# Audio tower on eight cores: layer norms from one sum and ScalarE's accumulated squares, maxima negated by ScalarE, pair 1's first products behind pair 0's turned rows

## Chip, cores, metric

One Trainium2 chip; the program runs on all 8 cores at once, each core with 8 of the 64 sequences and no exchange between cores. The metric is the device time of the slowest core in microseconds (us). Engines: TensorE (PE), VectorE (DVE), ScalarE (ACT), GpSimd (POOL), SyncE (SP), which issues the DMAs.

## The reference

The input is 64 sequences of 375 tokens, 64 features. The steps, cut to what matters:

```python
# token net: 2 tanh layers, |core|*out*out, 2 tanh layers, 15-tap convolution with stride 2 -> 188 tokens
h = tok(x)
# attention 0: 32 heads of 2, RMS norm on q and k, causal softmax
h = h + attn0(layernorm(h))
# mixture of 16 experts, top 2, then a layer norm with gamma and beta
h = h + moe(layernorm(h))
# attention 1: 8 heads of 8, layer norm on q and k, each row keeps its 56 largest scores
_, top_idx = jax.lax.top_k(attn, k_val)          # k_val = int(188 * 0.3) = 56
h = h + attn1(layernorm(h))
# ffn: only the 93 tokens with the largest router weight of each sequence get gelu MLP * weight, plus x
h = h + ffn(layernorm(h))
```

`_layernorm(x)` is `(x - mean) / sqrt(var + eps)` over the 64 features.

## The kernel before

Each core works on 4 pairs of sequences. Tiles hold 94 partitions (half of the 188 tokens) times 4 rows (half, sequence) of 64 features. For the experts and all behind them pair 0 is split in two halves, one for each sequence, so that stages there count n = 0, 1 (the sequences of pair 0) and 2, 3, 4 (pairs 1, 2, 3): "half norm" is one of two rows, "full norm" one of four.

Each engine has its own program. After a fixed start (pair 0's first products, pair 1's dense steps, constants) each engine follows a list written out by hand: `PE_ORDER`, `ACT_ORDER`, `POOL_ORDER`, `DVE_ORDER` (lines 213 to 300), whose entries name a stage, a pair and a step. `tok:i.e` is step e of pair i's token net and first products (0 the transposes, 1 to 3 the dense products, 4 `tok3`, 5 the convolution, 12 `hn0T`, 13 queries and keys); `rows:i.f` turns the split queries and keys (`zq`, `zk`) of attention 0; `a:i.n` is attention 0; `x:n.e` an expert; `score`, `exps`, `un`, `kept`, `val` are attention 1; `nt` is norm a, `h1` holds norm c, `mx` norms d and f, `bn` norm r. Engines wait on each other by semaphores (`wait_ge`).

The choice of the 56 largest scores is VectorE's: for each pair 8 chunks of 3 tiles of 128 x 188, each with 7 MATCH_REPLACE8 (line 1956) and 6 MAX8 (line 1951), 39 selection steps a chunk, 312 a pair, 1248 in all, behind a first MAX8 of each tile (line 1936). They are independent of most other work and serve as fill: `fill()` in VectorE's program takes the next number of the list `FILLS` (line 307) and issues so many of them, before each entry of the list and at most waits between dependent instructions. So `FILLS` decides which steps run while VectorE would wait. Step `max:i.k` makes the first maxima, and `exps` on ScalarE uses them negated (`nmax`, line 1939 on VectorE) as bias of Exp; `un:i.k` (line 1359) follows a chunk's last selection step, then `kept` on GpSimd, then `val` on TensorE.

A norm is `centre()` (lines 1674 to 1692): BATCH_NORM_STATS2 for each row, BATCH_NORM_AGGREGATE for each row, a centring operation; meanwhile ScalarE takes mean and variance from `mv` and makes Ln, Exp with -0.5 and a Square (lines 1416 to 1420), the inverse root and its square; `newton_round` (1667, 1670) does one round of correction. In the chip's ScalarE the functions sit in tables: Tanh and Ln need different ones, and an ACT_TABLE_LOAD stands before the first use of the other.

Of pair 0 VectorE splits the queries (`first_queries`, line 1730) and ScalarE and GpSimd the keys (`first_keys`, 1234 and 1490); in ScalarE's order the keys stand behind pair 1's tok:1.3. VectorE sets all constants first (lines 1601 to 1659).

Of the kernel before, what the change touches and what calls it, by code (L numbers as in the profile page):

```python
# [16 lines left out]
ALU = mybir.AluOpType  # L17
# [30 lines left out]
COUNT = {x: {"b": HD0, "g": HD1}.get(x, 1) for x in EPS}  # L48
# [92 lines left out]
def ln_steps(x):  # L141
    return [f"{x}_st", f"{x}_mv", f"{x}_cen"] + newton(x)
# [17 lines left out]
ACT_ROOT = ["log", "root", "square"]  # L160
# [28 lines left out]
ACT_EXPS = [f"e{k}" for k in range(CHUNKS)]  # L189
DVE_SCORE = [f"m{k}{x}" for k in range(CHUNKS) for x in ("t0", "t1", "t2", "n")]  # L190
# [33 lines left out]
x:2.5 x:2.6 tok:3.3 x:2.7 tok:3.4 x:2.8 tok:3.5 x:2.9 x:2.10 x:2.11 x:2.12 x:2.13 tok:3.12 x:2.14 tok:3.13 x:2.15
v1:0 a:2.0 x:2.17 a:2.1 val:0.2 moeT:2 a:2.2 a:2.3 val:0.3 a:2.4 a:2.5 val:0.4 a:2.6 a:2.7 val:0.5 a:2.8 a:2.9
hn2T:2 val:0.6 a:2.10 qk1:2 a:2.11 a:2.12 a:2.13 a:2.14 a:2.15 val:0.7 a:2.16 a:2.17 val:0.8 y0T:3 val:0.9 yn0T:3
val:0.10 proj0:3 val:0.11 rows:3.0 val:0.12 heads:1 hn1T:3 rows:3.1 val:0.13 score:1.0 score:1.1 rows:3.2 score:1.2
score:1.3 score:1.4 score:1.5 rows:3.3 score:1.6 rows:3.4 score:1.7 rows:3.5 val:0.14 rows:3.6 rows:3.7 val:0.15
# [1892 lines left out]
```

## Time and profile before

| | |
|---|---|
| median of 3 runs | 700.69 us (700.02 to 700.72) |
| profiled execution | 702.35 us, span of its slowest core 700.8 us |
| spans of the 8 cores | 691.9 to 700.8 us |
| VectorE busy | 544.8 us, 78% |
| TensorE busy (matmuls) | 464.5 us, 66% |
| ScalarE busy | 404.4 us, 58% |
| GpSimd busy | 159.0 us, 23% |
| DMA | 5.18 MB in all, most of it in the first 20 us |

The span is that of core 5, from its first to its last instruction; the execution's time is a little longer than the span. Busy shares are averages over stretches with different limits, so the stretches have to be looked at one by one.

### The profile page before, as it was taken

What the parts mean: (1) busy time and instruction counts of PE and PEld (TensorE: products, weight loads), DVE (VectorE), ACT (ScalarE), POOL (GpSimd) and SP (SyncE); (2) the same over time, 40 slices, a digit from 0 to 9 for tenths busy, and PEclk for the clock granted to TensorE, in tenths of its full rate; (3) what the DMA queues carried; (4) which work ended last, traced back from release to release, by engine and by line L of the source; (5) the groups of instructions that cost most, each with busy time, mean ns of one, the idle gap of its engine ahead of it and who ended that gap; (6) DMA issues with size and microseconds to landing.
All of it is one profiled execution on the core that took longest, in us unless ns stands there. A gap on an engine that the chain in (4) does not pass through costs nothing.

```text
span 700.8 us, 14663 instructions; the slowest of 8 cores (691.9 to 700.8 us)
## 1 busy us (share of the span) xinstructions
PE 464.5 (66%) x3707; PEld 275.3 (39%) x3707; DVE 544.8 (78%) x2672; ACT 404.4 (58%) x990; POOL 159.0 (23%) x188
## 2 busy tenths in 40 slices
PE   3578887889755989856798963985354455223245
PEld 1345455645443445544344642533232333112122
DVE  6441323354889999979999999999999999999823
ACT  2246858666993788889376896665483313311112
POOL 5000015330221640412262220470301000101100
PEclk9999789875855999965698995797755555555555
DMA  6000000000000000000000000000000000000000
GB/s 198 23 0 2 2 2 1 2 1 2 1 2 1 2 2 2 3 0 2 1 1 2 3 1 2 0 1 1 1 0 2 0 6 12 0 0 2 1 0 5
DMA packets 1758, 5.18 MB, mean 7 GB/s; under 512 B 162, under 2 KB 1038, under 8 KB 1548
## 3 DMA queue, kind: packets, MB, share of 16 engines
q1 hardware_dynamic: 1676, 4.25, 2.0%
q8 instruction: 31, 0.51, 0.3%
q14 instruction: 51, 0.42, 0.2%
HBM read 3.86 MB, written 0.39 MB: 6 GB/s over the span
## 4 chain that ended last, share of the span: by engine, by line
PE 30%; DVE 26%; issue 20%; ACT 19%; POOL 3%; DMA 1%; DVEq 1%; ACTq 0%; POOLq 0%; SPq 0%
DVE w_s L1956 9%; DVE m L1951 6%; PE ps_s L735 3%; PE ps_s L847 3%; PE ps_y L763 2%; ACT e_s L1352 2%; PE ps_s L744 2%; PE ps_y L864 2%; ACT w_s L1359 2%; ACT w_s L1344 2%; POOL hp L1526 1%; PE ps_vx L1023 1%; ACT w_s L1341 1%; ACT hrg L1290 1%; POOL e_s L1531 1%
## 5 line engine op out<-in xcount | busy, mean ns | idle before, releaser
L1956 DVE MATCH_REPLACE8 w_s<-m,w_s 128x188 f32<-128x188 f32 x672 | 221.7, 341 | 0.2 <-issue 0.2
L1951 DVE MAX8 m<-w_s 128x8 f32<-128x188 f32 x576 | 171.4, 344 | 0.0
L1531 POOL TENSOR_TENSOR e_s<-e_s,w_s 128x564 f32<-128x564 f32 x32 | 44.1, 1379 | 230.3 <-ACT w_s L1359 230.2
L1009 PE MATMUL ps_u<-pack_tok,e_s 128*128 128x128 f32 x64 | 23.9, 374 | 88.2 <-POOL e_s L1531 72.0
L1526 POOL TENSOR_TENSOR hp<-hrg 128x376 f32<-128x376 f32 (+1 forms) x80 | 65.8, 837 | 59.6 <-ACT hrg L1292 53.0
L1254 ACT ACTIVATE e<-ps_s 128x752 f32<-128x752 f32 x64 | 51.2, 801 | 29.4 <-PE ps_y L767 21.3
L847 PE MATMUL ps_s<-hn1T,pack_up 128*128 128x376 f32 (+1 forms) x160 | 62.6, 481 | 6.8 <-ACT hrg L1292 4.4
L1359 ACT ACTIVATE w_s<-w_s,nmax 128x188 f32<-128x188 f32 x96 | 36.6, 448 | 49.6 <-DVE w_s L1956 49.4
L1367 ACT COPY pt<-ps_u 128x380 f32<-128x380 f32 x64 | 30.6, 478 | 44.0 <-PE ps_u L1011 43.4
L1956 DVE MATCH_VALUE_LOAD w_s<-m,w_s 128x8 f32 x672 | 54.7, 81 | 0.4 <-ACT e_s L1352 0.4
L1290 ACT ACTIVATE hrg<-ps_s,pack_down 128x376 f32<-128x376 f32 (+1 forms) x80 | 41.6, 520 | 18.6 <-PE ps_s L848 14.2
L1009 PEld LDWEIGHTS ps_u<-pack_tok,e_s 128*128 128x128 f32 x64 | 9.2, 145 | 99.9 <-issue 98.2
L735 PE MATMUL ps_s<-hidden_keys,ident_b 128*128 128x496 bf16 x128 | 45.4, 442 | 2.1 <-ACT e L1255 1.9
L1023 PE MATMUL ps_vx<-pt,vp 128*32 128x188 f32 (+2 forms) x384 | 38.9, 357 | 10.9 <-ACT pt L1367 10.8
L1023 PEld LDWEIGHTS ps_vx<-pt,vp 128*32 128x32 f32 x384 | 31.1, 142 | 20.6 <-issue 17.9
L1352 ACT ACTIVATE e_s<-w_s,nmax 128x188 f32<-128x188 f32 x96 | 35.9, 446 | 4.0 <-PE ps_u L1011 3.8
L847 PEld LDWEIGHTS ps_s<-hn1T,pack_up 128*128 128x128 f32 x160 | 27.6, 207 | 25.5 <-issue 23.6
L864 PE MATMUL ps_y<-hp,pack_down 128*64 128x376 f32 (+1 forms) x160 | 29.2, 440 | 8.3 <-POOL hp L1526 8.1
L763 PE MATMUL ps_y<-e,vp 128*32 128x188 f32 x448 | 34.0, 381 | 1.1 <-ACT e L1255 1.1
L1936 DVE MAX8 m<-w_s 128x8 f32<-128x188 f32 x96 | 27.7, 344 | 8.8 <-ACT w_s L1344 8.5
L744 PEld LDWEIGHTS ps_s<-qT,kT 15*128 15x128 bf16 x512 | 20.4, 102 | 33.8 <-issue 33.6
L1292 ACT COPY hrg<-ps_s 128x376 f32<-128x376 f32 (+1 forms) x80 | 32.7, 409 | 0.0
(349 smaller groups left out, 978.1 us busy)
## 6 DMA issues: line engine op xcount, KB each, us to landing
pack_up<-in_up SPq DMA_DIRECT2D x1, 1160.5 KB, 12.5
x_in<-in_x SPq DMA_DIRECT2D x4, 187.5 KB
pack_attn<-in_attn SPq DMA_DIRECT2D x1, 666.5 KB, 9.9
pack_down<-in_down SPq DMA_DIRECT2D x1, 585.5 KB, 13.6
out<-x_in SPq DMA_DIRECT2D x4, 94.0 KB
pack_tok<-in_tok SPq DMA_DIRECT2D x1, 322.0 KB, 4.2
pack_taps<-in_taps SPq DMA_DIRECT2D x1, 275.4 KB
hsum<-in_rows SPq DMA_DIRECT2D x1, 2.5 KB
```

Of the source, the lines that this page charges most:

```text
L735: pe.matmul(ps_s[n % 2][:, b, 0:2 * UNIT], ident_b[:], hidden_keys[:].unsqueeze(1).broadcast_to([P, 2, UNIT]), start=True, stop=False, ski ...
L763: pe.matmul(o[32 * c:32 * c + 32, T * u:T * u + T], vp0[0][:, u, w], e0[:, n % 2, c, 0:T], start=(m == 0), stop=False, skip_group_check=True)
L847: pe.matmul(bank(e % 2)[:, c], w1e[:, e, :], hn1T_room[:, c], start=True, stop=True)
L1023: last = pe.matmul(ps_v[32 * g:32 * g + 32, T * u + n0:T * u + n1], vp1[m][:, u, 32 * h:32 * h + 32], pt[m][:, at:at + n1 - n0], start=(j ...
L1254: act.activation(dst[:, :, :, 0:T], src[:, :, :, 0:T], ACT.Exp)
L1290: act.activation(hr[:, e % RING, c], bank(e % 2)[:, c], ACT.Relu, bias=b1e[:, e:e + 1])\
L1352: last = act.activation(e_s[:, k, t, :], w_s[:, k, t, :], ACT.Exp, bias=nmax[:, k, t:t + 1])
L1359: last = act.activation(w_s[:, k, t, :], w_s[:, k, t, :], ACT.Exp, bias=nmax[:, k, t:t + 1])
L1526: pool.tensor_tensor(hp[:, e % RING, c], hr[:, e % RING, c], hg[:, e % RING, c], ALU.mult).then_inc(*pool_f.step(f"hp{e}"))
L1531: pool.tensor_tensor(e_s[:, k], e_s[:, k], w_s[:, k], ALU.subtract).then_inc(*pool_t.step(f"kept{k}"))
L1951: dve.max(m8[:, k, t, :], w_s[:, k, t, :]).then_inc(*dve_t.step(f"k{k}r{r}m{t}"))
L1956: dve.match_replace(w_s[:, k, t, :], m8[:, k, t, :], w_s[:, k, t, :], NEG)\
```

## The change

What it does: (1) every layer norm over 64 features takes one sum of all rows on VectorE (`tensor_reduce`), centres with it, and ScalarE squares the centred rows one by one with an accumulator; so its chain starts behind the centring and not beside it. (2) The first maxima are negated by ScalarE. (3) A one-element Tanh at the start and a one-element Ln behind each pair's last Tanh. (4) `tok3` adds its bias by one matmul of 384 columns ahead of the three products, for pair 0 in a bank of its own (`ps_y`) and before x3 is there. (5) Constants: GpSimd clears `z1`, `vp1`, `pt`; VectorE makes those of attention 1 and the experts later (`lc`), and those of attention 0 while it waits for norm b. (6) Pair 0's keys stand between pair 1's dense steps, `tok:1.4` and the convolution `tok:1.5` behind turned rows, v0 of pair 0 ahead of its queries and keys. (7) All four lists and `FILLS` are written anew. Last fill before pair 3's end: 249 steps instead of 256. Selection steps behind a norm's centring (for norm d behind the operation that follows it): c2 2 to 10, a3 4 to 6, d2 7 to 6, f2 1 to 10, c3 2 to 0, r0 1 to 6, d3 0 to 5, f3 2 to 8, c4 3 to 20, r1 1 to 10, d4 0 to 9, f4 6 to 6, r2 2 to 6. In the new list pair 0's 312 steps are used up at `h1:3`.

```diff
-COUNT = {x: {"b": HD0, "g": HD1}.get(x, 1) for x in EPS}
+COUNT = {x: {"b": HD0, "g": HD1}.get(x, D) for x in EPS}
...
 def ln_steps(x):
-    return [f"{x}_st", f"{x}_mv", f"{x}_cen"] + newton(x)
+    return [f"{x}_sum", f"{x}_cen"] + newton(x)
...
-ACT_EXPS = [f"e{k}" for k in range(CHUNKS)]
-DVE_SCORE = [f"m{k}{x}" for k in range(CHUNKS) for x in ("t0", "t1", "t2", "n")]
+ACT_EXPS = [f"{x}{k}" for k in range(CHUNKS) for x in "ne"]
+DVE_SCORE = [f"m{k}{x}" for k in range(CHUNKS) for x in ("t0", "t1", "t2")]
...
 PE_ORDER = """
-rows:0.0 x:0.16 x:1.16 x:2.16 x:3.16 x:4.16 tok:1.4 rows:0.1 rows:0.2 rows:0.3 tok:1.5 rows:0.4 rows:0.5 a:0.0
...
+x:4.16 x:0.16 x:1.16 x:3.16 x:2.16 tok:0.0 tok:0.1 tok:0.2 tok:0.3 tok:0.4 tok:0.5 tok:0.12 v0:0 tok:0.13 tok:1.0
+tok:1.1 tok:1.2 tok:1.3 rows:0.0 rows:0.1 rows:0.2 rows:0.3 tok:1.4 rows:0.4 rows:0.5 a:0.0 a:0.1 rows:0.6 rows:0.7
+a:0.2 tok:1.5 a:0.3 a:0.4 a:0.5 a:0.6 tok:1.12 a:0.7 a:0.8 tok:1.13 a:0.9 a:0.10 y0T:0 tok:2.0 a:0.11 tok:2.1 yn0T:0
...
 ACT_ORDER = """
...
+tok:0.0 tok:0.1 tok:0.2 tok:0.3 tok:0.4 tok:0.5 ra:0 tok:0.12 tok:0.13 rb:0 tok:1.0 v0:0 tok:1.1 keys0:0.0 tok:1.2
+keys0:0.1 keys0:0.2 tok:1.3 rows:0.0 rows:0.2 tok:1.4 rows:0.4 a:0.0 a:0.1 rows:0.6 a:0.2 tok:1.5 a:0.3 ra:1 a:0.4
...
+rg:2 val:0.7 a:2.13 a:2.14 val:0.8 a:2.15 parts1:1.0 y0T:3 val:0.9 parts:3.1 val:0.10 parts1:1.1 val:0.11 yn0T:3
+un:0.7 parts:3.2 parts1:1.2 val:0.12 rows:3.0 rc:3 rows:3.1 val:0.13 heads:1 rows:3.2 val:0.14 score:1.0 score:1.1
...
 DVE_ORDER = """
-nt:1 sc:1 yn:0 h1:0 lg:0 G:0 yn:1 h1:1 nt:2 lg:1 G:1 mx:0 nh:0 fq:0 sc:2 mx:1 max:0.0 max:0.1 max:0.2 nh:1 max:0.3
...
+nt:0 sc:0 lc:0.0 fk:0 lc:0.1 lc:0.2 frow:0.1 frow:0.3 frow:0.5 frow:0.7 nt:1 yn:0 sc:1 h1:0 lg:0 G:0 yn:1 h1:1 nt:2
...
-CORE_SCALED = 6
+CORE_SCALED = 4
 POOL_CONSTANTS = 7
-DVE_CONSTANTS = 44
+POOL_CLEARED = 12
+FIRST_CONSTANTS = 24
+DVE_CONSTANTS = 39
...
             def first_tok3(i):
...
-                pe.wait_ge(*act_a.of("x3", i))
+                else:
+                    pe.wait_ge(*act_a.of("x3", i))
+                o = (ps_x if i else ps_y)[0:XT, 0:3 * P].rearrange("p (j c) -> p j c", j=3)
+                pe.matmul(o, ones[BIAS_ROW:BIAS_ROW + 1, 0:XT], tok_brow.unsqueeze(1).broadcast_to([1, 3, P]),
+                          start=True, stop=False, skip_group_check=True)
+                if i == 0:
+                    pe.wait_ge(*act_a.of("x3", 0))
                 for j in range(3):
-                    o = ps_x[0:XT, P * j:P * j + P]
-                    pe.matmul(o, x3[:, XT * j:XT * j + XT], tok_w[:, 3, :], start=True, stop=False)
-                    last = pe.matmul(o, ones[BIAS_ROW:BIAS_ROW + 1, 0:XT], tok_brow, start=False, stop=True)
+                    last = pe.matmul(o[:, j], x3[:, XT * j:XT * j + XT], tok_w[:, 3, :], start=False, stop=j == 2,
+                                     skip_group_check=True)
...
         @block.scalar
         def _(act):
+            act.wait_ge(zeroed, 1)
+            act.activation(spark[:, 1:2], spark[:, 0:1], ACT.Tanh)
             act.wait_ge(loaded["tok"], 16)
...
                 act.wait_ge(*pe_a.of("tok3", i))
-                act.activation(x4[:].rearrange("p j c -> p (j c)"), ps_x[0:XT, 0:3 * P], ACT.Tanh).then_inc(*act_a.step("x4"))
+                act.activation(x4[:].rearrange("p j c -> p (j c)"), (ps_x if i else ps_y)[0:XT, 0:3 * P], ACT.Tanh).then_inc(*act_a.step("x4"))
+                act.activation(spark[:, 1:2], spark[:, 0:1], ACT.Ln)
...
             def exps1(i, k):
 
-                act.wait_ge(*dve_s.of(f"m{k}n", i))
+                act.wait_ge(*dve_s.of(f"m{k}t2", i))
+                act.activation(nmax[:, k, :], m8[:, k, :, 0], ACT.Copy, scale=-1.0).then_inc(*act_s.step(f"n{k}"))
+                act.wait_ge(*act_s.of(f"n{k}", i))
...
             def norm_root(tag, n, done, rows):
 
-                act.wait_ge(*done.of(f"{tag}_mv", n))
-                root(mv[:, rows, 1], lnt[:, 0, rows], lnt[:, 1, rows], tag, n)
+                steps = act_root[tag]
+                act.wait_ge(*done.of(f"{tag}_cen", n))
+                for m in range(rows.start, rows.stop):
+                    last = act.activation(squared[:, m, :], cen[:, m, :], ACT.Square, accum_out=lnt[:, 1, m:m + 1])
+                last.then_inc(*steps.step("sum"))
+                act.wait_ge(*steps.of("sum", n))
+                root(lnt[:, 1, rows], lnt[:, 2, rows], lnt[:, 3, rows], tag, n)
...
+            pool.memset(z1[:].rearrange("p k n h s d -> p (k n h s d)").bitcast(F32), 0.0).then_inc(const_pool, 1)
+            for m in range(2):
+                pool.memset(vp1[m][:], 0.0).then_inc(const_pool, 1)
+                pool.memset(pt[m][:], 0.0).then_inc(const_pool, 1)
...
             def centre(src, tag, i, steps, between=None, rows=slice(0, 4)):
 
-                for n in range(rows.start, rows.stop):
-                    last = dve.bn_stats(stats[:, n, :], src[:, n, :])
-                last.then_inc(*steps.step(f"{tag}_st"))
-                fill()
-                dve.wait_ge(*steps.of(f"{tag}_st", i))
-                for n in range(rows.start, rows.stop):
-                    last = dve.bn_aggr(mv[:, n, :], stats[:, n, :])
-                last.then_inc(*steps.step(f"{tag}_mv"))
-                fill()
-                dve.wait_ge(*steps.of(f"{tag}_mv", i))
-                dve.scalar_tensor_tensor(cen[:, rows], over(mv[:, rows, 0]), -1.0, src[:, rows], ALU.mult, ALU.add)\
+                dve.tensor_reduce(lnt[:, 0, rows], src[:, rows], AX_X, ALU.add).then_inc(*steps.step(f"{tag}_sum"))
+                fill()
+                dve.wait_ge(*steps.of(f"{tag}_sum", i))
+                dve.scalar_tensor_tensor(cen[:, rows], over(lnt[:, 0, rows]), -1.0 / D, src[:, rows], ALU.mult, ALU.add)\
                    .then_inc(*steps.step(f"{tag}_cen"))
...
                     dve.max(m8[:, k, t, :], w_s[:, k, t, :]).then_inc(*dve_s.step(f"m{k}t{t}"))
-                fill()
-                dve.wait_ge(*dve_s.of(f"m{k}t2", i))
-                dve.tensor_scalar(nmax[:, k, :], m8[:, k, :, 0], -1.0, None, ALU.mult).then_inc(*dve_s.step(f"m{k}n"))
```

`later_constants` (`lc`) is the code that VectorE ran at its start, cut in three: five small memsets behind the ones that GpSimd made (`lc:0.0`), the gains and biases of attention 1 (`lc:0.1`), the split of the experts' second bias (`lc:0.2`).

## Rows read from the trace of the kernel before

**Rows 1.** Stretches: from:to, us, busy us PE, PEld, DVE, ACT, POOL, PEclk, DMA, GB/s.

```profile
0.00:60.00 60.00, 36.13 (x192) 22.24 (x196) 28.00 (x87) 22.59 (x42) 11.43 (x17) 1.00 0.21 65
60.00:165.00 105.00, 90.35 (x858) 55.00 (x853) 35.03 (x147) 75.72 (x200) 27.33 (x47) 0.80 0.01 2
165.00:308.00 143.00, 113.39 (x1156) 68.58 (x1154) 126.52 (x644) 110.64 (x261) 41.77 (x48) 0.79 0.01 2
308.00:664.00 356.00, 207.47 (x1444) 120.31 (x1444) 345.90 (x1766) 187.69 (x472) 77.11 (x75) 0.66 0.01 2
```

**Rows 2.** Timeline of VectorE: start us, us, line, operation [idle before, releaser].

```profile
308.39 0.87 DVE L1936 MAX8 m<-w_s 128x8 f32<-128x188 f32 x3 [2.96 <-ACT w_s L1344]
```

**Rows 3.** VectorE's waits, 308 to 665 us: total us, times, longest.

```profile
DVE m L1936 <- ACT w_s L1344: 3.7, 4, 3.0
DVE lnt L1667 <- ACT lnt L1420: 2.8, 4, 1.0
```

**Rows 4.** Timeline of all engines, 0 to 34 us.

```profile
6.91 1.28 ACT L1144 ACT_TABLE_LOAD   x1 [6.91 <-PE ps_vx L618]
...
14.24 1.59 PE L628 MATMUL ps_vx<-hidden,pack_tok 128*128 128x375 f32 x2 [1.43 <-ACT hidden L1152]
15.93 0.58 ACT L1155 ACTIVATE hidden<-ps_vx,pack_tok 128x375 f32<-128x375 f32 x1 [1.83 <-PE ps_vx L628]
...
16.65 0.76 PE L638 MATMUL ps_vx<-pack_tok,hidden 128*125 128x128 f32 x2 [0.82 <-ACT hidden L1155]
...
21.09 0.49 ACT L1160 ACTIVATE x<-ps_vx 125x384 f32<-125x384 f32 x1 [4.59 <-PE ps_vx L639]
...
25.53 1.28 ACT L1416 ACT_TABLE_LOAD   x1 [1.35 <-DVE mv L1682]
...
26.82 0.30 ACT L1416 ACTIVATE lnt<-mv,eps 94x4 f32<-94x4 f32 x1
...
32.43 0.68 PE L674 MATMUL ps_y<-pack_attn,hn0T 128*60 128x128 f32 x2
```

**Rows 5.** Timeline of ScalarE: four small copies in a row.

```profile
35.53 0.53 ACT L1137 COPY vp<-ps_y 128x64 f32<-128x64 f32 x4
```

**Rows 6.** Timeline, pair 0's queries and keys to the first score matmul.

```profile
42.62 0.44 DVE L1745 CAST zq<-resc 94x128 bf16<-94x128 f32 x1
...
45.43 0.84 ACT L1240 CAST zk<-qk 94x768 bf16<-94x768 f32 x1
...
48.87 0.41 ACT L1244 CAST zk<-e 94x256 bf16<-94x256 f32 x1 [1.02 <-POOL e L1496]
...
51.80 1.99 PE L649 MATMUL ps_vx<-x,pack_taps 125*94 125x128 f32 x8
...
54.84 0.94 PE L735 MATMUL ps_s<-hidden_keys,ident_b 128*128 128x496 bf16 x2
```

**Rows 7.** Timeline of VectorE where selection steps fill the waits.

```profile
298.01 0.59 DVE L1677 BATCH_NORM_STATS2 stats<-h 94x6 f32<-94x64 f32 x4
298.52 0.33 DVE L1951 MAX8 m<-w_s 128x8 f32<-128x188 f32 x1
298.78 0.35 DVE L1682 BATCH_NORM_AGGREGATE mv<-stats 94x2 f32<-94x6 f32 x4
299.05 0.32 DVE L1951 MAX8 m<-w_s 128x8 f32<-128x188 f32 x1
...
173.69 0.41 DVE L1917 TENSOR_REDUCE n<-qk 94x32 f32<-94x256 f32 x1
174.02 0.08 DVE L1956 MATCH_VALUE_LOAD w_s<-m,w_s 128x8 f32 x1
...
309.47 0.87 DVE L1936 MAX8 m<-w_s 128x8 f32<-128x188 f32 x3
```

**Rows 8.** Timeline of VectorE, norm r of pair 3.

```profile
678.92 0.60 DVE L1677 BATCH_NORM_STATS2 stats<-h 94x6 f32<-94x64 f32 x4
...
681.09 0.16 DVE L1667 SCALAR_TENSOR_TENSOR lnt<-mv,lnt 94x4 f32<-94x4 f32 x1 [0.56 <-ACT lnt L1420]
```

More of the change, by code:

```diff
@@ L159 @@
 POOL_PARTS = ["rq1", "rk1", "rc1", "rq2", "rk2", "rc2"]
-ACT_ROOT = ["log", "root", "square"]
+ACT_ROOT = ["sum", "log", "root", "square"]
 ROOTS = "abcdfgr"
@@ L224 @@
[L224 to L228, printed above, removed]
@@ new lines @@
+qk1:2 a:2.10 a:2.11 a:2.12 val:0.7 a:2.13 a:2.14 val:0.8 a:2.15 val:0.9 a:2.16 a:2.17 y0T:3 val:0.10 val:0.11 yn0T:3
+val:0.12 proj0:3 rows:3.0 heads:1 rows:3.1 val:0.13 rows:3.2 hn1T:3 val:0.14 score:1.0 score:1.1 rows:3.3 val:0.15
+score:1.2 score:1.3 score:1.4 score:1.5 score:1.6 rows:3.4 rows:3.5 score:1.7 rows:3.6 rows:3.7 val:0.16 v0:3 y1T:0
+gate:3 yn1T:0 proj1:0 gT:3 x:3.0 x:3.1 v1:1 x:3.2 x:3.3 x:3.4 x:3.5 h3T:0 x:3.6 x:3.7 route:0 x:3.8 x:3.9 ffz0:0
+x:3.10 x:3.11 ffz1:0 x:3.12 x:3.13 ffo:0 x:3.14 x:3.15 ffT:0 a:3.0 a:3.1 x:3.17 val:1.0 moeT:3 a:3.2 a:3.3 a:3.4
@@ new lines @@
+score:1.6 exps:1.5 exps:1.6 rows:3.6 score:1.7 val:0.15 rows:3.7 un:1.0 exps:1.7 v0:3 y1T:0 hn1T:3 yn1T:0 gexp:3
+gT:3 rr:0 x:3.0 un:1.1 x:3.1 v1:1 x:3.2 x:3.3 x:3.4 x:3.5 h3T:0 x:3.6 x:3.7 un:1.2 route:0 x:3.8 x:3.9 gelu0:0
+x:3.10 x:3.11 gelu1:0 x:3.12 x:3.13 un:1.3 ffo:0 x:3.14 x:3.15 ffT:0 a:3.0 a:3.1 moec:3 val:1.0 a:3.2 rd:3 a:3.3
+a:3.4 un:1.4 a:3.5 rf:3 a:3.6 a:3.7 val:1.1 a:3.8 hn2T:3 a:3.9 a:3.10 a:3.11 a:3.12 val:1.2 un:1.5 rg:3 a:3.13
+a:3.14 val:1.3 a:3.15 val:1.4 y0T:4 parts1:2.0 val:1.5 parts1:2.1 val:1.6 yn0T:4 val:1.7 parts1:2.2 val:1.8 un:1.6
@@ new lines @@
+val:2.9 parts1:3.2 heads:3 un:2.5 score:3.0 score:3.1 score:3.2 exps:3.0 val:2.10 exps:3.1 score:3.3 val:2.11
+score:3.4 score:3.5 exps:3.2 exps:3.3 exps:3.4 exps:3.5 un:2.6 score:3.6 val:2.12 val:2.13 exps:3.6 un:2.7 score:3.7
+val:2.14 val:2.15 exps:3.7 v1:3 y1T:2 yn1T:2 rr:2 h3T:2 un:3.0 route:2 gelu0:2 gelu1:2 ffo:2 ffT:2 val:3.0 val:3.1
+un:3.1 val:3.2 val:3.3 un:3.2 val:3.4 val:3.5 un:3.3 val:3.6 val:3.7 un:3.4 val:3.8 val:3.9 un:3.5 val:3.10 val:3.11
+un:3.6 val:3.12 val:3.13 un:3.7 val:3.14 val:3.15 y1T:3 yn1T:3 rr:3 h3T:3 route:3 gelu0:3 gelu1:3 ffo:3 ffT:3
@@ L1691, in centre @@
                     fill()
-                newton_round(mv[:, rows, 1], lnt[:, 0, rows], lnt[:, 1, rows], tag, i, steps)
+                newton_round(lnt[:, 1, rows], lnt[:, 2, rows], lnt[:, 3, rows], tag, i, steps)
             def over(x, n=D):
@@ L1799, in projected @@
                 centre(h1, "c", n, dve_f, rows=rows)
-                dve.scalar_tensor_tensor(hn1[:, rows], cen[:, rows], ROOT_SCALE["c"], over(lnt[:, 0, rows]), ALU.mult, ALU.mult).then_inc(*dve_f.step("hn1"))
+                dve.scalar_tensor_tensor(hn1[:, rows], cen[:, rows], ROOT_SCALE["c"], over(lnt[:, 2, rows]), ALU.mult, ALU.mult).then_inc(*dve_f.step("hn1"))
             def gates(n):
@@ L1880, in mixed @@
                 dve.wait_ge(*dve_f.of("dg", n))
-                dve.scalar_tensor_tensor(mn[:, rows], mn[:, rows], ROOT_SCALE["d"], over(lnt[:, 0, rows]), ALU.mult, ALU.mult).then_inc(*dve_f.step("dn"))
+                dve.scalar_tensor_tensor(mn[:, rows], mn[:, rows], ROOT_SCALE["d"], over(lnt[:, 2, rows]), ALU.mult, ALU.mult).then_inc(*dve_f.step("dn"))
                 fill()
@@ L1890, in mixed @@
                 centre(h2, "f", n, dve_f, rows=rows)
-                dve.scalar_tensor_tensor(hn2[:, rows], cen[:, rows], ROOT_SCALE["f"], over(lnt[:, 0, rows]), ALU.mult, ALU.mult).then_inc(*dve_f.step("hn2"))
+                dve.scalar_tensor_tensor(hn2[:, rows], cen[:, rows], ROOT_SCALE["f"], over(lnt[:, 2, rows]), ALU.mult, ALU.mult).then_inc(*dve_f.step("hn2"))
             def norm_heads(n):
```

323 lines of the change are left out of this document (154 added, 169 removed), and 15 rows, old and new, of the table FILLS.

## The prediction

> **What bounds the kernel now.** I read the table of stretches first [rows 1], then VectorE's waits, then the timeline of the start, of the place where pair 1's scores arrive, and of the tail. The core does not have one limit. In the last long stretch, 308 to 664 us, VectorE is busy 345.9 of 356 us and nothing else is near that. From 0 to 60 us no engine is full: a chain of single steps runs there. From 60 to 308 us TensorE (90 of 105, then 113 of 143 us), ScalarE (76, then 111) and VectorE (35, then 127) share the load, and the chain of waits changes engine every few steps. From 664 us on it is a chain again, the tail of pair 3. So a microsecond of VectorE work is worth a microsecond from 308 us on, and less before; a microsecond of chain is worth one in the first 60 us and in the tail.
>
> Where the stretches meet shows in VectorE's waits. At 308.39 it stands idle 2.96 us until ScalarE has copied pair 1's first scores [rows 2]; all 312 selection steps of pair 0 are done by then. That point I call the meeting point. Behind it VectorE is idle 10 us in 356, 2.8 of them waiting on ScalarE's root of a norm [rows 3].
>
> **Part 1, the first 60 us.** Today's chain [rows 4]: weights, transposes; then ScalarE loads its table at 6.91 for 1.28 us. The added Tanh on a cleared cell puts that load ahead of the weights: it waits only for GpSimd's first memsets. Gain 1.28. Next, pair 0's fourth token product: six 128-column matmuls in turn, 16.65 to 21.0, between x3 (ready 16.51) and the Tanh at 21.09. The change sends the bias ahead as one matmul of 384 columns. Its price is not in the trace; the nearest row is 375 columns, 1.59 us, and the bounds are that and 0.38 for one pass of 128 columns. I take 1.6. It starts where tok2's product ends (15.83) while ScalarE's 0.58 us Tanh runs, so 0.8 us of it shows; three products of 0.72 remain. 5.26 us from tok2's end to the Tanh becomes 3.8: gain 1.4. Then the Ln on the cleared cell, queued right behind the Tanh, loads the other table while TensorE runs the convolution (1.99 us): the 1.28 us at 25.53 leaves the path. It needs that cover; without it nothing is gained, as the load still costs 1.28. VectorE's constants end at 24.3 today, level with h0, so this gain would be lost had they stayed. The change takes z1, vp1, pt and the late constants out of VectorE's start, five large memsets and some 15 small operations; GpSimd, busy 11 of the first 60 us [rows 1], does the large ones, in time if they end by 37 us.
>
> Against it: norm a's sum of squares moves to ScalarE. Ahead of the roots stand 0.6 and 0.4 us of VectorE today, statistics and aggregates [rows 8]. There will be a reduce (0.41), the centring (0.4) and four Squares with accumulator. No row shows such a Square. Lower bound: four copies of 64 columns in 0.53 us [rows 5]; upper: two activations of 0.2 to 0.3 us each, the small one in rows 4, for every Square: 4 x 0.4 = 1.6. I take 0.9, as the row nearest in shape is the copy and an extra read must be added. The step gets 0.8 us longer (0.4 to 1.5). Also the value product goes ahead of queries and keys on TensorE: two matmuls of 0.68 us by the row, less their overlap: 1.25 us on the path. Sum to queries and keys: -1.28 -1.4 -1.28 +0.8 +1.25 = -1.9 us.
>
> Then the larger part. Today ScalarE runs all of pair 1's dense steps before pair 0's keys: VectorE's queries are ready at 43.06, the keys' first copy starts at 45.43, the last ends 49.28, and the first score matmul stands at 54.84, behind 4.3 us of tok3 and 2 us of pair 1's convolution [rows 6]. After the change the keys start behind pair 1's second dense step. Walking it with today's durations: queries ready at 43.06 - 1.9 + 0.25 (five small memsets ahead of them) = 41.4; keys at 37.9, 40.7, 42.3, done 42.7; four turned rows by 44.8; tok3 with its one bias matmul 3.4 us; two rows 1.3; scores at 49.5. Gain 5.3 us against 54.84 (3 to 6).
>
> **Part 2, 60 to 308 us.** ScalarE gets four Squares in seven full norms, two in six half norms, eight negations (no row; near 0.2 to 0.3, the smallest activation): 7 x 0.9 + 6 x 0.45 + 8 x 0.2 = 10.6 us, on top of 186 us in 248. VectorE loses more than it could use. The table loads of pairs 1 to 3 only move from the root to behind the Tanh. TensorE saves about 0.9 us in each of three tok3. Of the 10.6 I count a third, ScalarE's share of what the three engines are busy there (186 of 204 + 162 + 186 us) [rows 1]: +3.5; of TensorE's 2.7 I count 1.7, as it is the fullest. The meeting point moves by -5.3 + 3.5 - 1.7 = -3.5 us. The granted clock of TensorE is 0.80 and 0.79 in these two stretches [rows 1], a mix of its two levels, 2.4 and 1.2 GHz; I leave it as it is. Ends: if none of it is on the path -7, if two thirds are 0. The new list gives VectorE no selection step between pair 2's proj and pair 1's first maxima; before, it had 16 there. It idles some 10 us, with work done earlier, so this costs only if pair 0's last step is late: un:0.7 now stands ahead of parts1 and heads:1 in ScalarE's queue.
>
> **Part 3, from the meeting point on.** A full norm's four statistics take 0.51 us of the VectorE stream (298.01 to 298.52), its four aggregates 0.27 (298.78 to 299.05), and a reduce of 256 elements takes 0.33 (173.69 to 174.02) [rows 7]. Saved 0.45 each; eight norms stand between 308 and 664 us (r0, d3, f3, c4, r1, d4, f4, r2): 3.6. A negation with its wait takes 0.21, from the end of the maxima at 309.26 [rows 2] to the next at 309.47; where steps fill the wait about half of that. I take 0.15 for each of 24: 3.6. Behind the norm's centring the lists now hold 5 to 20 selection steps of 0.3 us, where 1 to 3 stood: the longer root is covered, and most of the 2.8 us of waits too. I take 1.5 (bounds 3 and -3, as the new lists could open other waits). Sum -8.7.
>
> The Trainium skill (VectorE: DVE Perf Modes, section Rules for kernel authors) says to expect the slowest operation of VectorE from tensor_reduce on a hot path, and to restructure. By that the replacement should lose; the trace disagrees, 0.33 against 0.78 us. Had the reduce cost 1.2, the 3.6 us would be lost and not won. On the loads, the skill (ScalarE: Activation LUTs, section What ACT_TABLE_LOAD costs) adds a drain of about 1.38 us to each 1.28; the Ln behind the load at 25.53 starts at 26.82, so no drain shows. By the page two hidden loads would be worth 2.8 us more.
>
> **Part 4, the tail.** Norm r of pair 3 is bare: 678.92 to 681.09 today [rows 8]. +0.8 us as in part 1.
>
> **Sum.** -3.5 -8.7 +0.8 = -11.4, say -11. The profiled execution took 702.35 us with a span of 700.8 and 1.5 us around it; the runs have 700.69 as median. 702.35 - 11 = 691.3, 1.66 less in the runs: 690.
>
> **Rivals.** (a) Only one half pays: ScalarE's new work eats the front (-7 left, 693.5), or new idle time eats VectorE's (-5, 696). For it: ScalarE at 77% from 165 to 308 us with a third of the chain. Against: the new FILLS keep 249 selection steps for the very end, so nobody starves VectorE there. 0.25. (b) Both are larger: meeting point at -7, waits closed: -7 -10 = 682 to 687. 0.12. (c) Slower: each of 14 full and 6 half norms stands on the path with its longer root (0.8 and 0.5: 14.2 us), and heads:1 waits 2 us for un:0.7; less 5.3 of the front and 7.2 of trimming this gives +4, 704. It decides once the longer roots cost over 12.5 us, 0.65 for each norm. Against it: from 308 us on today's whole wait for these roots is 2.8 [rows 3], and before it TensorE has other work queued. 0.05. (d) The added Ln doesn't take the load off the path, because the set chosen for it lacks Exp or another load follows: -1.3 for pair 0 lost, +1.28 for each of four pairs: 6 us lost, 696; 0.03, inside (a)'s range.
>
> **Chances.** Forecast (687 to 693) 0.55, (a) with (d) 0.28, (b) 0.12, (c) 0.05. About 0.2% is what a measurement of this kernel can tell from no change. Faster 0.92, the same 0.03, slower 0.05. The range 683 to 697 takes in (a), most of (b).
>
> **What would show it.** No load beside x0 and none before norm a's Ln; first score matmul near 49.5 us; first maxima of pair 1 near 305; VectorE 7 us less busy from there to the last selection step; norm r of pair 3 about 3.0 us from start to last root. Wrong if four Squares take over 1.6 us, if idle time before norm roots grows behind the meeting point, or if TensorE's granted clock (0.66 there) moves.

## The result, and the profile after

The changed kernel takes 710.4 us (median of 4 runs, 706.8 to 713.6) against 700.7 before: ratio 1.014, 95% interval 1.0116 to 1.0163. It is 10 us slower where 11 us faster was forecast. Some executions of any of these kernels run slower, with one die at a lower granted clock; every ratio here leaves them out. The profiled execution took 713.6 us, with a span of 712.0 us on core 5.

Two lines of the page of the changed kernel, in tenths over 40 slices of the span:

```profile
DVE  5251223256999998759999799996999999999813
PEclk9998978895756999955598795578565555555555
```

The table of stretches of the changed kernel (columns as in [rows 1]):

```profile
0.00:60.00 60.00, 37.67 (x196) 21.45 (x196) 24.30 (x68) 25.28 (x55) 15.10 (x23) 1.00 0.22 65
60.00:165.00 105.00, 87.18 (x863) 53.49 (x859) 33.91 (x123) 81.15 (x241) 27.54 (x47) 0.84 0.01 2
165.00:308.00 143.00, 111.86 (x1157) 66.85 (x1151) 124.41 (x599) 117.34 (x311) 43.35 (x49) 0.80 0.01 2
308.00:664.00 356.00, 220.48 (x1413) 124.16 (x1411) 332.69 (x1635) 197.63 (x555) 74.97 (x74) 0.62 0.01 2
```

Against [rows 1]: from 308 to 664 us VectorE is busy 332.7 us, not 345.9, with 1635 operations, not 1766; 80 of these 131 are the trimmed ones (7 in each of 8 norms, 24 negations), the others came later. It stands idle 23 us where it stood idle 10. Over the whole span its busy time fell from 544.8 to 534.0 us, so the trimming took place. ScalarE's rose from 404.4 to 431.1. TensorE is busy 220.5 us with 1413 matmuls where it was busy 207.5 with 1444, at a granted clock of 0.62 against 0.66.

VectorE's waits of the changed kernel, 308 to 664 us (total us, times, longest):

```profile
DVE m L1952 <- ACT w_s L1359: 7.9, 14, 4.4
DVE lnt L1689 <- ACT lnt L1437: 3.8, 8, 0.6
DVE qk L1920 <- PE ps_vx L927: 3.5, 1, 3.5
DVE h L1983 <- PE ps_u L1076: 3.1, 1, 3.1
```

The wait for a norm's root is 3.8 us where [rows 3] had 2.8: by this view the longer roots are nearly free. The waits for scores (3.7 to 7.9), for the projection before the queries (3.5) and for pair 2's projected rows (3.1) grew. These are waits for what the chain brings, not for the norm.

Timeline of VectorE, first maxima of pairs 1, 2 and 3, changed kernel:

```profile
308.85 0.87 DVE L1952 MAX8 m<-w_s 128x8 f32<-128x188 f32 x3 [4.43 <-ACT w_s L1359]
...
430.09 0.86 DVE L1952 MAX8 m<-w_s 128x8 f32<-128x188 f32 x3
...
536.42 1.75 DVE L1952 MAX8 m<-w_s 128x8 f32<-128x188 f32 x6
```

The same for pairs 2 and 3 in the kernel before (pair 1 is [rows 2]):

```profile
414.05 0.85 DVE L1936 MAX8 m<-w_s 128x8 f32<-128x188 f32 x3
...
512.97 0.87 DVE L1936 MAX8 m<-w_s 128x8 f32<-128x188 f32 x3
```

Pair 2's scores come 16 us later, pair 3's 23 us later. VectorE does not stand idle in front of either, as it has picks to do until then; over the whole stretch it is idle 13 us more than before.

The start did what was forecast. Timeline of the changed kernel, from tok2's product over the bias ahead to the Tanh, and the first score matmul:

```profile
13.12 1.59 PE L632 MATMUL ps_vx<-hidden,pack_tok 128*128 128x375 f32 x2 [1.42 <-ACT hidden L1163]
14.64 1.64 PE L642 MATMUL ps_y<-hsum,ones 1*125 1x384 f32 x2
...
17.95 0.49 ACT L1171 ACTIVATE x<-ps_y 125x384 f32<-125x384 f32 x1 [2.57 <-PE ps_y L647]
...
49.45 1.03 PE L749 MATMUL ps_s<-hidden_keys,ident_b 128*128 128x496 bf16 x2
```

Norm r of pair 3 in the changed kernel, the bare one (compare [rows 8]):

```profile
689.16 0.41 DVE L1698 TENSOR_REDUCE lnt<-h 94x4 f32<-94x256 f32 x1
689.69 0.42 DVE L1701 SCALAR_TENSOR_TENSOR cen<-lnt,h 94x256 f32<-94x256 f32 x1
690.20 0.26 ACT L1444 ACTIVATE squared<-cen 94x64 f32<-94x64 f32 x1 [4.59 <-DVE cen L1701]
690.37 0.19 ACT L1444 ACTIVATION_READ_ACCUMULATOR squared<-cen 94x1 f32 x1
...
691.08 0.18 ACT L1444 ACTIVATION_READ_ACCUMULATOR squared<-cen 94x1 f32 x1
691.36 0.30 ACT L1433 ACTIVATE lnt<-lnt,eps 94x4 f32<-94x4 f32 x1
...
692.35 0.16 DVE L1689 SCALAR_TENSOR_TENSOR lnt<-lnt 94x4 f32<-94x4 f32 x1 [2.24 <-ACT lnt L1437]
```

From the first operation to Newton's first step: 3.19 us, against 681.09 - 678.92 = 2.17 in [rows 8]. Each bare norm is 1.02 us longer. Before, the root stood beside the centring; now it stands behind the centring and four Squares.

### The profile page after: what moved, and what is told of

Its sections match the earlier page's. It is cut to its first block, busy times and chain, and to the rows that moved or that the text cites. A ratio compares the mean times of both kernels' runs of the same rounds, so it can differ in the third digit from the quotient of the medians.

```text
span 712.0 us, 14664 instructions; the slowest of 8 cores (699.3 to 712.0 us)
## 1 busy us (share of the span) xinstructions
PE 477.5 (67%) x3691; PEld 277.1 (39%) x3691; DVE 534.0 (75%) x2498; ACT 431.1 (61%) x1187; POOL 163.5 (23%) x194
## 3 DMA queue, kind: packets, MB, share of 16 engines
q1 hardware_dynamic: 1676, 4.25, 2.0%
## 4 chain that ended last, share of the span: by engine, by line
PE 34%; ACT 23%; issue 20%; DVE 19%; POOL 2%; DMA 1%; ACTq 1%; DVEq 0%; POOLq 0%; SPq 0%
DVE w_s L1969 7%; DVE m L1964 5%; PE ps_s L749 4%; PE ps_s L866 3%; PE ps_y L777 3%; ACT squared L1444 2%; ACT e_s L1369 2%; PE ps_y L883 2%; PE ps_s L758 2%; ACT w_s L1359 2%; POOL hp L1544 2%; ACT w_s L1376 2%; PE ps_vx L1042 1%; ACT pt L1384 1%; ACT w_s L1356 1%
## 5 line engine op out<-in xcount | busy, mean ns | idle before, releaser
L1964 DVE MAX8 m<-w_s 128x8 f32<-128x188 f32 x576 | 168.9, 338 | 0.0
L866 PE MATMUL ps_s<-hn1T,pack_up 128*128 128x376 f32 (+1 forms) x160 | 67.4, 512 | 6.2 <-ACT hrg L1307 3.0
L1969 DVE MATCH_VALUE_LOAD w_s<-m,w_s 128x8 f32 x672 | 50.8, 76 | 1.6 <-ACT e_s L1369 0.8
L866 PEld LDWEIGHTS ps_s<-hn1T,pack_up 128*128 128x128 f32 x160 | 29.4, 220 | 27.0 <-issue 25.3
L883 PE MATMUL ps_y<-hp,pack_down 128*64 128x376 f32 (+1 forms) x160 | 31.5, 472 | 6.0 <-POOL hp L1544 5.6
L1952 DVE MAX8 m<-w_s 128x8 f32<-128x188 f32 x96 | 27.5, 343 | 10.0 <-ACT w_s L1359 9.8
## 6 DMA issues: line engine op xcount, KB each, us to landing
pack_attn<-in_attn SPq DMA_DIRECT2D x1, 666.5 KB, 11.3
```

The costliest lines, as they stand in the source:

```text
L866: pe.matmul(bank(e % 2)[:, c], w1e[:, e, :], hn1T_room[:, c], start=True, stop=True)
L883: pe.matmul(ps_y[r:r + D, c], w2e[:, e, :], hp[:, e % RING, c], start=(e == 1), stop=(e >= E - 2), skip_group_check=True).then_inc(*pe_f.s ...
L1964: dve.max(m8[:, k, t, :], w_s[:, k, t, :]).then_inc(*dve_t.step(f"k{k}r{r}m{t}"))
L1969: dve.match_replace(w_s[:, k, t, :], m8[:, k, t, :], w_s[:, k, t, :], NEG)\
```

## The experiments

Three things were changed together: the start (early table loads, the bias ahead, keys and constants in another order), the arithmetic (sums and Squares; the negation), and the lists with the picks' places. "Picks" are selection steps. Where a norm or a maximum has a slot fewer or more than the list was made for, its picks go to the slot before.

### Start, lists and arithmetic apart

e2 is the changed kernel with both pieces of arithmetic undone and the old lists behind the start:

```diff
-                dve.tensor_reduce(lnt[:, 0, rows], src[:, rows], AX_X, ALU.add).then_inc(*steps.step(f"{tag}_sum"))
+                for n in range(rows.start, rows.stop):
+                    last = dve.bn_stats(stats[:, n, :], src[:, n, :])
...
-                act.activation(nmax[:, k, :], m8[:, k, :, 0], ACT.Copy, scale=-1.0).then_inc(*act_s.step(f"n{k}"))
```

> Only the start is changed: the early table loads, the bias product ahead, the keys and constants reordered; bn_stats norms, maxima negated on VectorE, and the lists of the kernel before from the rows of pair 0 on. Prediction's own step: 3.5 to 5.3 us earlier at the first score product, of which the meeting point at pair 1's first maxima keeps 3.5, so 696 to 698 us. Rival: nothing of it is left at the end, since pair 0's picks fill VectorE until 308 us whenever they start: 700 to 701. Second rival: the whole change loses at the start already: above 702.

Measured 691.0 us, ratio 0.986 (0.984 to 0.988); once more, as e16, 690.5:

> The front-only kernel again, for the comparison with the spliced lists on the same chip: 691 us, 690 to 692.5.

The start alone gains 10 us, more than any of the three cases allowed. So the rest of the change loses 19. First maxima of pair 1 in e2, on its slowest core (core 6):

```profile
297.24 0.87 DVE L1954 MAX8 m<-w_s 128x8 f32<-128x188 f32 x3 [2.94 <-ACT w_s L1361]
```

e1 keeps the new arithmetic and takes only the lists back.

> The changed kernel's arithmetic (sums and squares for the norms, maxima negated on ScalarE, the early table loads, the bias ahead) with the step lists and the placing of the picks of the kernel before, from the rows of pair 0 on; the picks of a slot that the new norm no longer has go to the slot before it. Theory A, the time is lost in the new lists, which spend pair 0's picks by 293 us and then leave VectorE idle: about 692 to 698 us, under the 700.7 before. Theory B, the time is lost in the arithmetic, by the four Squares and the copy that now stand in ScalarE's stream and make every score chain longer: 705 to 712, as the changed kernel. Theory C, both kinds of loss are half: about 700 to 704.

722.6 us, ratio 1.032 (1.030 to 1.034). Theory A falls: the lists are not the loss, they repair part of it.

e3 keeps the new start and lists and undoes the arithmetic.

> The changed kernel's start, step lists and placing of picks, with both arithmetic changes undone: norms by bn_stats and bn_aggr, maxima negated on VectorE. Theory A (lists): 705 us or more, as VectorE gets its 11 us of work back on top of the idle time. Theory B (arithmetic on ScalarE): 695 to 700 us, since the score chains are short again.

693.3 us, 0.990 (0.988 to 0.991): theory B, and below its range. e4 puts back only the norms, e8 only the negation, both with the new lists; e5 and e6 add the sums or the negation alone to e2.

> The changed kernel with only the norms put back to bn_stats and bn_aggr (maxima still negated on ScalarE, new lists). If the Squares on ScalarE are what makes the second half's scores 10 to 15 us late: about 700 us. If the lists are: 709 to 713 us, no better than the changed kernel. If the two kinds of work share the loss: about 705.

> The changed kernel (710.4 us) with only the negation of the maxima put back on VectorE; sums and Squares, new lists. If the two costs simply add: 693.3 + 14.1 = 707.4 us. If the negation costs more where ScalarE is already fuller: 703 to 706. If it costs nothing there: 710.

> The front-only kernel (691.0 us) plus the norms from one sum and ScalarE's four Squares; maxima negated on VectorE; lists of before. With the new lists the sums cost 14.1 us (710.4 against 696.3), some 0.6 us for each of the 23 norms; in a norm that waits for nothing else, the time from the first VectorE operation to the end of the Newton step went from 2.59 to 3.61 us. Theory, each norm on the chain costs its 1.0 us: 23 x 1.0 = 23 us, so 714. Rival, the old lists have more slack at the norms than the new ones: 14 us or less, so 705 or under.

> The front-only kernel (691.0 us) plus only the negation of the maxima on ScalarE; bn_stats norms, lists of before. With the new lists the negation costs 3.0 us (696.3 against 693.3). If that is the price of a copy and a wait in ScalarE's stream ahead of each of 32 groups of exponentials: 693 to 697 us. If the lists of before, fitted to the negation on VectorE, make it dear: 700 or more. If it does what the prediction said: 687 to 690.

e4 is 696.3 us (0.994, 0.992 to 0.996): the Squares. e8 is 708.2 (1.011, 1.008 to 1.014): the two costs add. e5 is 714.9 (1.022, 1.018 to 1.025), as the price by chain said. e6 is 695.9 (0.994, 0.992 to 0.996): the price of a copy and a wait, and no gain.

All eight, in us (the new start in each):

| arithmetic | lists of before | new lists |
|---|---|---|
| as before | 691.0 (e2) | 693.3 (e3) |
| negation on ScalarE | 695.9 (e6) | 696.3 (e4) |
| sums and Squares | 714.9 (e5) | 708.2 (e8) |
| both | 722.6 (e1) | 710.4 (changed kernel) |

The sums cost 24 us with the lists of before and 15 with the new ones. The negation costs 2 to 8, and never gains. The new lists are worth 12 us to the new arithmetic and cost the old one 2. The table compares two given sets of lists; what lists fitted anew to either arithmetic would give was not tried.

VectorE's waits, 308 to 664 us, in e2 and then in e5:

```profile
DVE lnt L1684 <- ACT lnt L1437: 1.7, 3, 0.7
```

```profile
DVE lnt L1688 <- ACT lnt L1436: 15.0, 8, 2.5
```

With one to three picks behind the centring the wait for the root shows, 15.0 us in 8 times; with the new lists' many picks it is 3.8 in the same view. Yet 15 of the 24 us are lost all the same. The work that waits for the norm's rows is late whatever VectorE does meanwhile; the delays of the next section, which add no work, point to that.

### What of the sums costs: load or chain

e7 adds four Squares of a constant on ScalarE behind each root of e2; nobody waits for them.

```diff
                 root(mv[:, rows, 1], lnt[:, 2, rows], lnt[:, 3, rows], tag, n)
+                act.wait_ge(const_dve, 1)
+                for m in range(rows.start, rows.stop):
+                    act.activation(squared[:, m, :], ones[0:TP, 0:D], ACT.Square, accum_out=lnt[:, 1, m:m + 1])
```

> The front-only kernel (691.0 us, bn_stats norms) with the four Squares added on ScalarE right behind each norm's root, on a constant, with nothing waiting for their result: ScalarE's stream has the same 84 or so added instructions, the norm's own chain is as short as before. Theory A, the longer chain of each norm is what costs: within 3 us of 691. Theory B, the 23 us that the Squares take of ScalarE's stream cost, whoever waits for them: 700 or more, as much as the sums themselves.

697.4 us (690.6 to 700.0, nine runs), 0.998 (0.995 to 1.000). Between the two theories: the load costs 6 to 7 us where nobody waits for it. The runs lie far apart, and the profiled one is the fastest of them, 690.6 us, so its trace shows less of this cost than the median.

e9 lengthens the chain and loads none of the four engines: the word that a root is done goes through SyncE, a relay.

```diff
-                dve.wait_ge(*act_root[tag].of("square", i))
...
+                    dve.wait_ge(relayed, relays[0])
...
+                    for _ in range(12):
+                        sp.wait_ge(*act_root[tag].of("square", at))
+                    sp.sem_inc(relayed, 1)
```

> The front-only kernel (691.0 us, bn_stats norms) in which the word that a norm's root is done goes to VectorE by way of SyncE, which passes it on after a dozen waits: each norm's chain is longer by what these take, near 1 us, and ScalarE, VectorE, GpSimd and TensorE carry no instruction more. The dummy Squares, which load ScalarE and lengthen no chain, cost some 7 us; the sums cost 24 us with the same lists. Theory A, the rest of the 24 us is the longer chain: 691 + 23 x (the measured delay), so 705 to 714 us for about 1 us. Theory B, the chain is covered by the picks on VectorE and the 24 us is something else, such as VectorE's reduce: under 697.

Norm r of pair 3 in e9, from the root's last step to Newton's first:

```profile
675.17 0.20 ACT L1443 ACTIVATE lnt<-lnt 94x4 f32<-94x4 f32 x1
676.10 0.16 DVE L1696 SCALAR_TENSOR_TENSOR lnt<-mv,lnt 94x4 f32<-94x4 f32 x1 [1.17 <-SPq L611]
```

The first operation stood at 673.32, so Newton comes at +2.79, 0.62 us later than in [rows 8]. The time is 697.9 us, 0.998 (0.997 to 1.000): 6.9 us for 23 x 0.62 = 14.3 us of chain. Neither theory: half. (e2 was measured on another chip, where the kernel before took 700.7 us and not 699.2; by the ratios the cost is 8.4 us. Differences between chips are as uncertain as that.)

e14 has 26 waits in place of 12.

> The front-only kernel (691.0 us) with the delay between a norm's root and VectorE's Newton step about doubled, to near 1.3 us, by 26 waits on SyncE in place of 12. Theory A, the chain costs in proportion (6.9 us for 23 x 0.62): 704 to 706 us. Theory B, the first part of a delay is covered by picks and the rest is not: 709 or more. Theory C, delays are covered, and the 6.9 us had another cause: 698.

The same stretch of e14, whose first operation stood at 692.98, and VectorE's waits from 308 to 664 us:

```profile
694.84 0.20 ACT L1443 ACTIVATE lnt<-lnt 94x4 f32<-94x4 f32 x1
696.47 0.16 DVE L1696 SCALAR_TENSOR_TENSOR lnt<-mv,lnt 94x4 f32<-94x4 f32 x1 [1.87 <-SPq L611]
```

```profile
DVE lnt L1696 <- SPq L611: 12.8, 8, 2.5
```

Newton at +3.49, 1.32 us later. 717.6 us, 1.026 (1.023 to 1.030): theory B. The first 0.62 us of each norm cost 6.9 us, the next 0.70 cost 19.7, more than 23 x 0.70 = 16.1. A bare delay, with no added work at all, loses as much as the sums, and in the same places: its meeting point is 306.3 us and 366.0 us lie behind it up to the last selection step, where e5 has 305.3 and 366.9 and e2 292.6 and 353.9 (medians over the cores). It is a longer delay than that of the sums, though; the lengths follow below.

e13 puts the dummy Squares of e7 ahead of the root, which waits for them.

> The front-only kernel (691.0 us) with bn_stats norms and four dummy Squares of a constant on ScalarE ahead of each norm's root, which waits for them: ScalarE's part of a norm is as in the changed kernel, VectorE's as before. Theory A, ScalarE's stream held up ahead of the root is the whole loss: 712 to 716 us, as with the real sums (714.9). Theory B, load and chain add up as measured apart (6.7 us, and 6.9 us for 0.62 us of chain, here 1.1 us): 708 to 711. Theory C, the rest of the loss is in VectorE's own part of the norm (reduce, centring and the picks between): 700 to 705.

Norm r of pair 3, first operation at 687.39:

```profile
688.56 0.26 ACT L1445 ACTIVATE squared<-ones 94x64 f32<-94x64 f32 x1 [4.72 <-DVE mv L1705]
...
689.72 0.30 ACT L1434 ACTIVATE lnt<-mv,eps 94x4 f32<-94x4 f32 x1
...
690.71 0.16 DVE L1690 SCALAR_TENSOR_TENSOR lnt<-mv,lnt 94x4 f32<-94x4 f32 x1 [1.71 <-ACT lnt L1438]
```

710.5 us, 1.015 (1.012 to 1.017): theory B by its number. The added work is that of e7, 80 Squares (the expectation of e7 has 84); moved ahead of the root they cost 19.5 us and not 6 to 7. So ScalarE's part by itself costs 19.5 us, where the sums cost 23.9. The other 4.4 may be VectorE's part, the reduce and the picks placed around it; that was not tried by itself.

e10 takes one Square over all rows and lets VectorE sum it by a second reduce:

```diff
+                act.activation(squared[:, rows, :], cen[:, rows, :], ACT.Square).then_inc(*act_root[tag].step("sum"))
+                act.wait_ge(*done.of(f"{tag}_ssq", n))
...
+                dve.tensor_reduce(lnt[:, 1, rows], squared[:, rows], AX_X, ALU.add).then_inc(*steps.step(f"{tag}_ssq"))
```

> Front-only with the norms from one sum, but one Square over the four rows without an accumulator, whose squares VectorE sums by one tensor_reduce, so ScalarE has one instruction more in a norm and not eight; lists of before. The chain of a norm is about as long as with four Squares (a reduce of 0.42 us stands for 0.7 us of accumulating). If ScalarE's load is a third of the loss and the chain two thirds, as the dummy Squares say: 714.9 less 5 to 8, so 706 to 710 us. If the load of ScalarE were all: 695. If neither: 715.

713.5 us, 1.020 (1.018 to 1.022), near the last of the three cases. ScalarE has fewer instructions and almost nothing is won: the chain is nearly as long. By the mean over 23 norms and eight cores, worked out from the traces, a norm takes from its first operation to the end of Newton's second step:

| kernel | us | longer than e2 | costs |
|---|---|---|---|
| e2, start only | 3.47 | | |
| e9, short relay | 3.97 | 0.50 | 6.9 |
| e13, dummy Squares ahead | 4.25 | 0.78 | 19.5 |
| e10, one wide Square | 4.27 | 0.80 | 22.5 |
| e5, the sums | 4.37 | 0.90 | 23.9 |
| e14, long relay | 4.75 | 1.28 | 26.5 |

An estimate from these rows: a straight line between the two relays gives 17 us for the sums' 0.90 us of chain, and e7's 6 to 7 us of load make 23 to 24, as measured; for e13 the same gives 20 to 21 against 19.5. So some 17 us of the sums' cost are chain and 6 to 7 load. e10 does not fit: its chain gives 14 us, its load on ScalarE is small, and 22.5 are lost; VectorE's second reduce stands there, and no run tries it alone. That the expectation of e5 came out (23 x 1.0 us of chain, 714) was luck in part, as a microsecond of chain has no fixed price.

### Parts of the start, and a faster version

> The front-only kernel (691.0 us) without the early table loads: no Tanh ahead of the first wait and no Ln right behind each Tanh. The prediction had 1.28 us for each of the two at the start, 2.6 in all, of which a meeting point keeps two thirds: 692.7 to 693.6 us. Rival: since the Ln stands behind all four pairs' Tanh, each later pair saves a load on the chain as well: 695 to 697. Rival: a load fewer or more on the chain is covered: 691.

> The front-only kernel (691.0 us) with the bias of the third token product put back behind the products, as three products of one row. The prediction had 1.4 us at the start and 0.9 us of TensorE's time for each of the three later pairs, of which 1.7 were counted in all: 692 to 694 us. Rival: TensorE is the bound before pair 1's maxima, so all of 4.1 us comes back: 695. Rival: nothing comes back: 691.

e11: 691.9 us, 0.991 (0.988 to 0.994). e12: 694.3 us, 0.992 (0.991 to 0.994). By the ratios they cost 3 and 4 us, by the medians 1 and 3, and e11's interval touches that of e2; the two are not told apart by time. At the first score matmul they are (medians over the cores): 49.7 us in e2, 51.9 in e11 and 53.2 in e12. The loads are worth 2.2 us there, where 2.6 was forecast; the bias ahead is worth 3.5, where 1.4 for pair 0 and 0.9 for pair 1's tok3 was. In all they make between two fifths and four fifths of the start's gain. The rest, keys and constants in the new order, was not tried by itself.

e15 takes the old arithmetic, the new start, the new lists up to pair 1's first maxima and the lists of before behind them.

> Arithmetic of the kernel before (bn_stats norms, maxima negated on VectorE), the changed start, the new lists and picks up to pair 1's first scores and first maxima, and the lists of before from there on. If the gain of the new lists ahead of that point (some 4 us) and the shorter second half of the lists of before (some 5 us) are independent: 686 to 688 us. If the first part only borrows from the second: 691 to 693.

688.0 us, ratio 0.982 (0.980 to 0.985), 2.5 us under e16 on the same chip: the lowest of all, though the two intervals overlap. The first case holds by its number, and not by its reason: the new lists were to gain some 4 us ahead of pair 1's first maxima, and these stand at 293.1 us in e15 (median over the cores), 291.4 in e16 and 292.6 in e2. In the profiled executions its cores lie closer together instead, 682.3 to 687.8 us against e16's 680.8 to 689.6. First maxima of pairs 1, 2 and 3 in e15, on its slowest core:

```profile
292.98 0.87 DVE L1954 MAX8 m<-w_s 128x8 f32<-128x188 f32 x3 [4.62 <-ACT w_s L1361]
...
400.34 0.86 DVE L1954 MAX8 m<-w_s 128x8 f32<-128x188 f32 x3
...
500.32 0.87 DVE L1954 MAX8 m<-w_s 128x8 f32<-128x188 f32 x3
```

## Why the prediction was wrong

Medians over the eight cores of each profiled execution, worked out from the traces, in us (the last two columns are differences between medians; the last selection step is taken at its start):

| kernel | first score matmul | pair 1's first maxima | from there to the last selection step | behind it |
|---|---|---|---|---|
| before | 56.0 | 305.9 | 354.3 | 37.2 |
| changed | 49.6 | 304.9 | 360.3 | 38.5 |
| e2, start only | 49.7 | 292.6 | 353.9 | 37.1 |
| e3, and new lists | 48.6 | 291.3 | 360.1 | 37.1 |
| e8, and the sums | 49.5 | 304.7 | 361.5 | 38.1 |
| e5, start and sums | 50.7 | 305.3 | 366.9 | 38.2 |

- **Part 1 was right in its place and low in its worth.** The first score matmul stands at 49.45 us (49.5 forecast). The four Squares take 1.07 us (0.9 taken, bounds 0.53 and 1.6), the bias ahead 1.64 (1.6 taken). From tok2's end to the Tanh 3.24 us are left (14.71 to 17.95, where 3.8 was forecast). But at the meeting point the start is worth 13.3 us (305.9 to 292.6) by these executions, where 5.3 and 1.7 for tok3 were counted.
- **Up to the meeting point two large misses nearly cancel, by luck.** It was to move by -3.5 us and moved by -1.0 (305.9 to 304.9), as a start worth 6 us more than counted stands against ScalarE's new work, which costs 10 us more than counted.
- **Part 2 holds the first step that failed: "Of the 10.6 I count a third".** It priced the Squares as load, by ScalarE's share of what three engines are busy, at +3.5 with the negations. They are chain for the larger part. The sums move the meeting point by 304.7 - 291.3 = 13.4 us, and the start's 13 us are spent before it is reached. As load alone they cost less: e7's meeting point is 293.1 (in its fastest execution), e13's, with the same Squares ahead of the root, is 302.2, and e14's, with no added work, 306.3.
- **Part 3 missed by the most: -8.7 forecast, +6.0 measured (354.3 to 360.3).** The step that failed is its premise that "a microsecond of VectorE work is worth a microsecond from 308 us on". VectorE's saved work, 10.8 us by its busy time over the span, did not shorten the stretch, as the scores came later; VectorE's idle time grew by 13 us. "The longer root is covered" nearly holds with the new lists: VectorE waits 3.8 us for roots, and the sums add 1.4 us behind the meeting point (360.1 to 361.5), though 3.6 were to be gained. The loss there is the lists' (353.9 to 360.1 with the old arithmetic), for which -1.5 was counted, with a loss of 3 as the worst bound. With the old lists it is the sums' (353.9 to 366.9).
- **The negation** was to gain 3.6 us. It saves VectorE's 0.21 us and puts a 0.21 us copy and a wait ahead of each chunk's exponentials on ScalarE: +4.9 us alone (e6 against e2), +3.0 with the new lists (e4 against e3).
- **Part 4**: the bare norm is 1.0 us longer, 0.8 forecast.
- **Rival (c) had the mechanism and the direction**, with a chance of 0.05: longer roots on the path. Its number, 704, is too low. It priced the longer roots at 14.2 us, for 20 norms; there are 23 (80 Squares are 17 norms with four and 6 with two). That the sums cost 14.1 with the new lists and the negation on ScalarE (710.4 against 696.3) does not confirm this: the 14.1 are already less what VectorE saves, which (c) takes off separately, and with the lists of before they are 24. The argument against (c) was the 2.8 us of waits in [rows 3]. That view tells how long VectorE waits, and VectorE had picks to do. Its second mechanism, heads:1 behind un:0.7, was not tried.
- **The sum** by the table: start -13.3, new lists -1.3 and sums +13.4 ahead of the meeting point; lists +6.2 behind it; tail +1.3. That is 6.3; what else the start, the negation and the sums do behind it adds up to nothing. The measured difference is 9.7. The profiled execution of the kernel before is a late one: its median core takes 697.4 us, where 73 other executions of it have 694.1 in the median; the changed kernel's median core takes 703.7 there and 703.8 over its four. 703.8 - 694.1 is 9.7. So some 3 us of the start's 13.3 can be that one execution (over their executions the median cores of before and e2 differ by 11.3, and the times by 9.7).

The Trainium skill (VectorE: DVE Perf Modes, section Rules for kernel authors) warned of tensor_reduce on a hot path. The rows go against it here too: the reduce takes 0.41 us in the norm above, the statistics alone 0.60 in [rows 8]. The replacement lost all the same, for the most part by ScalarE's Squares ahead of the root (e13).

**Open**: why the start is worth more at the meeting point than the 6.3 us at the first score matmul (56.0 to 49.7) (13.3 by these executions, some 10 if the late one is allowed for); which part of the new lists costs the 6 us; why the second part of a delay costs more than its length; where 8 of e10's us go.

## What to carry to other kernels

A step that two engines hand to and fro has a price as chain and a price as load, and they must be read from different views. Ask of each lengthened step who needs its result last, not who waits in the row: an engine that is kept busy with filler shows no wait, and the chain behind it is late all the same. A cheap test is a relay through an idle engine: it gives the price of a longer chain before any arithmetic is rewritten. Try two lengths, as the price does not grow in proportion.

Hand-made lists and picks belong to the arithmetic they were made for. Measure a change of arithmetic with both sets: here the same lists were worth -12 us with one and +2 with the other.

## What was not expected of the hardware

- A Square with an accumulator is two instructions. The groups of ScalarE's rows in the changed kernel:

```profile
L1444 ACT ACTIVATE squared<-cen 94x64 f32<-94x64 f32 x80 | 19.5, 250 | 12.1 <-DVE cen L1701 12.1
L1444 ACT ACTIVATION_READ_ACCUMULATOR squared<-cen 94x1 f32 x80 | 15.5, 194 | 0.0
```

  Their pitch is 0.24 us a pair, since the read runs beside the next Square. The 12.1 us before them are ScalarE idle until VectorE has centred. The Trainium skill (ScalarE: Activation LUTs, section What ACT_TABLE_LOAD costs) has 186 ns plus 0.833 ns an element for an ACTIVATE with immediate operands, 239 ns at 64 columns; the rows agree.
- A delay costs less than its length at first and more past that: 0.62 us in each of 23 norms cost 6.9 us, 0.70 more cost 19.7.
- TensorE's granted clock from 308 to 664 us is 0.62 on core 5 of the changed kernel against 0.66 before ([rows 1]), a mix of its two levels, 2.4 and 1.2 GHz, with 13 us more busy time for 31 matmuls fewer. It does not go with the lost time from kernel to kernel: over the cores it is 0.62 to 0.63 in e3 (693.3 us), 0.62 to 0.65 in e2 (691.0) and 0.63 to 0.64 in e14 (717.6). What sets it was not tried.
